# TensorE's order at the end of a product network: two transposes moved amid the last full tile's finish, a joint double sum split by columns into three

## Chip, cores and metric

The kernel runs on one core of one Trainium2 chip. The metric is the device time of one execution in microseconds. The core's engines work side by side: TensorE (matmuls and transposes into PSUM), VectorE and ScalarE (copies and pointwise work), GpSimd (here it issues the gathers), SyncE (here it issues single row loads).

## What is computed

For 2048 samples, 26 embedding rows of 64 numbers each are read from tables in HBM. From them come a linear layer and, for each of 256 outputs, the length of a weighted sum of the rows; both go through a small hidden layer. In the reference, cut to what matters:

```
emb = tables[jnp.arange(N_FEAT)[None, :], inputs]          # 2048 x 26 x 64
flat = emb.reshape(B, N_FEAT * EMBED)
lz = flat @ lin_w + lin_b                                  # 2048 x 256
delta = jnp.einsum('bfe,of->boe', emb, inner_w)
lp = jnp.sqrt(jnp.sum(delta * delta, axis=-1))             # 2048 x 256
h = jax.nn.relu(jnp.concatenate([lz, lp], axis=1) @ w1 + b1)   # 2048 x 32
return jax.nn.sigmoid(h @ w2 + b2)                         # 2048 x 1
```

All of it is in float32.

## The kernel before

The kernel has two rewritings. The linear layer and its part of w1 are folded into one matrix per feature ahead of the tiles (`fold`, L296 to L302), so that the linear part of the hidden layer is a sum over features. The squared length is written as a double sum over pairs of features: for each sample the 26 x 26 products of its rows (the gram matrix) are summed with the weights `ww`, the products of inner_w's rows with themselves.

The samples form 16 tiles of 128. Tiles 0 to 14 are units 0 to 14. Tile 15 is cut into two small units, 15 (`FULL`) and 16 (`FINAL`), of 64 samples each, which share one buffer of pairs and one finish. Buffers of embeddings, turned data and pairs alternate between two.

GpSimd issues the gathers of all units in order (L252), 26 for a full unit and 12 for a small one; one gather fetches 128 rows. The first block of a small unit has a short chunk whose rows SyncE loads one by one (L209, `short`). Each unit's features lie in four blocks, k = 0 to 3. For each unit TensorE runs these functions, in an order written out by hand:

- `turn(u, k)` (L304 to L322) waits for the block's gathers and for the copy of the block ahead of it, and transposes the block into the one bank `turned`. ScalarE copies blocks 0 and 2 to `xt`, VectorE blocks 1 and 3 (`keep_turned`, L392; lines L397, L400 to L402).
- `linear(u, k)` (L324 to L335) adds the block's part of the hidden layer in `head`. It has no wait of its own.
- gram (L344 to L358, in `products`): steps of 16 samples for each half, two in a small unit and four in a full one, into two alternating banks. ScalarE and VectorE each copy half of every step to `pairs` (`keep_pairs`, L404; line L414).
- `finish(t)` (L362 to L379): the double sum (L368), 2 halves of the outputs x 7 groups of pairs = 14 matmuls against 128x128 weights, which the trace shows as 28; then a wait for `lp`, 8 head matmuls as the trace counts them (L374); then a wait for `hid`, and the output (L378). Between them VectorE clips the sums (`square`, L544), ScalarE takes the root (`lp`, L460), and VectorE makes the hidden layer (`hid`, L553).

The order is turn 0, turn 1, linear 0, turn 2, linear 1, turn 3, gram, linear 2, linear 3, finish, for each unit; unit 15 has no finish, and tile 15 has its one after unit 16:

```
for u in range(FINAL + 1):
    turn(u, 0)
    products(u)
    if u != FULL:
        finish(min(u, FULL))
```

ScalarE's and VectorE's programs have fixed orders as well: copies of the unit's turned blocks, copies of its pairs step by step, then root, or clip and hidden layer. In `pairs` of tile 15, unit 15 has columns 0 to 63 and unit 16 columns 64 to 127, in each two halves of 32 samples. At the end ScalarE takes the sigmoid of all tiles (L463) and SyncE stores (L219).

Of the kernel before, what the change touches and what calls it, by code (L numbers as in the profile page):

```python
# [5 lines left out]
def product_network_kernel(  # L6
# [28 lines left out]

    B, F = r_inputs.shape
    _, V, E = tables.shape
    O = inner_w.shape[0]
    HID = w1.shape[1]
    P = 128  # L40
# [6 lines left out]
    L, Q = 4, 7  # L47
# [5 lines left out]
    STEP_B = QUAD * GROUPS  # L53
    STEPS = HB // STEP_B
    GRAMS = 2
    BUF = 2
# [4 lines left out]
    FULL = TILES - 1  # L61
    FINAL = FULL + 1
    FIRST_STEP = [u * STEPS for u in range(FULL + 1)] + [FULL * STEPS + SB // STEP_B, (FULL + 1) * STEPS]
# [4 lines left out]
    def is_small(u):  # L68
        return u >= FULL

    def blocks(u):
        return SMALL_BLOCKS if is_small(u) else BLOCKS

    def half(u):
        return SB if is_small(u) else HB
# [4 lines left out]
    def landed(u, k):  # L80

        return sum(16 * sum(not is_lent(v, c, h) for c in blocks(v)[k] for h in range(2))
                   for v in range(u % BUF, u + 1, BUF))
# [8 lines left out]
    with ctx:  # L92
        def sb(name, shape, dt=fp32):
            return ctx.enter_context(nc.sbuf_tensor(name, shape, dt))

        def sem(name):
            return ctx.enter_context(nc.semaphore(name))

        def bank(name):
            return ctx.enter_context(nc.psum_tensor(name, [P, BANK], fp32))  # L100
# [15 lines left out]
        pairs = [sb(f"pairs{s}", [P, Q, P]) for s in range(BUF)]  # L116
# [9 lines left out]
        ww = sb("ww", [P, Q, OH, P])  # L126
# [12 lines left out]
        sums = bank("sums")  # L139
# [31 lines left out]
        pairs_kept = [sem("pairs_kept_act"), sem("pairs_kept_dve")]  # L171
        square_done = sem("square_done")
# [83 lines left out]
        def in_half(x, t, h):  # L256

            if is_small(t):
                return x.rearrange("p (v h b) -> p h v b", v=2, h=2)[:, h, :, :]
            return x[:, h * HB:(h + 1) * HB]  # L260

        @block.tensor
        def _(pe):
            pe.wait_ge(ident_ready, 1)
            pe.wait_ge(inner_spread, 1)
            for oh in range(OH):
                last = nc.tensor.transpose(
                    gram[0][:, 0, oh * P:(oh + 1) * P],
                    inner_rows[:, oh, :, :].rearrange("p l f -> p (l f)"), ident[:, :])
            last.then_inc(outer_turned, 1)  # L270
            for q in range(Q):
                if q >= 2:
                    pe.wait_ge(ww_ready, q - 1)
                for oh in range(OH):
                    last = nc.tensor.transpose(
                        gram[1][:, q % 2, oh * P:(oh + 1) * P],
                        inner_cols[:, oh, q, :, :].rearrange("p l f -> p (l f)"), ident[:, :])
                last.then_inc(column_turned, 1)
            pe.wait_ge(small_loaded, 16 * 5)
            for oh in range(OH):  # L280
                last = nc.tensor.matmul(bias_ps, w1_sb[:, oh, :], lin_b_sb[:, oh:oh + 1],
                                        start=(oh == 0), stop=(oh == OH - 1))
# [3 lines left out]
            for i in range(LIN_BANKS):  # L286
                if i >= 2:
                    pe.wait_ge(linT_kept[i % 2], i // 2)
                for k in range(2 * i, min(2 * i + 2, FH)):
                    for oh in range(OH):  # L290
                        col = (k % 2 * OH + oh) * P
                        last = nc.tensor.transpose(gram[0][:, i % 2, col:col + P], lin_sb[:, k, oh::OH], ident[:, :])
                last.then_inc(lin_turned, 1)
            for i in range(LIN_BANKS):
                pe.wait_ge(linT_kept[i % 2], i // 2 + 1)
                for f in range(4 * i, min(4 * i + 4, F)):  # L296
                    bk, col = divmod(f, HALF_F)
                    for oh in range(OH):
                        last = nc.tensor.matmul(head[bk][:, col * HID:(col + 1) * HID],  # L299
                                                linT[:, f, oh, :, :].rearrange("p r e -> p (r e)"),  # L300
                                                w1_sb[:, oh, :], start=(oh == 0), stop=(oh == OH - 1))
            last.then_inc(fold_done, 1)  # L302

            def turn(u, k):  # L304
                s, n = u % BUF, u * NB + k
                pe.wait_ge(gathered[s][k], landed(u, k))
                if n >= 1:
                    pe.wait_ge(xt_kept[(k - 1) % 2], (n - 1) // 2 + 1)
                if u in LENT and LENT_C in blocks(u)[k]:
                    pe.wait_ge(lent_loaded[LENT.index(u)], P * 16)  # L310
                if is_small(u) and SHORT_C in blocks(u)[k]:
                    pe.wait_ge(short_loaded[u - FULL], 2 * SHORT_P * 16)
                for i, c in enumerate(blocks(u)[k]):
                    if is_small(u) and c == SHORT_C:
                        rows, src = SHORT_P, short[u - FULL][:, :, :]
                    elif u in LENT and c == LENT_C:
                        rows, src = P, lent[LENT.index(u)][:, :, :]
                    else:
                        rows, src = P, emb[s][:, c, :, :]
                    last = nc.tensor.transpose(turned[:, i * P:i * P + rows], src.rearrange("p h e -> p (h e)"),  # L320
                                               ident[0:rows, 0:rows])
                last.then_inc(tile_turned, 1)  # L322

            def linear(u, k):  # L324
                s, hb = u % BUF, half(u)
                b0 = SB if u == FINAL else 0
                if is_small(u):
                    features = [c * 4 + fq for c in blocks(u)[k] for fq in range(2 if c == SHORT_C else 4)]
                else:
                    features = [fh * FH + c for c in blocks(u)[k] for fh in range(2)]  # L330
                for f in features:
                    for h in range(2):
                        rows = slice(h * E, (h + 1) * E)
                        nc.tensor.matmul(head[h][0:HID, b0:b0 + hb], fold[rows, f, :], xt[s][rows, 0:hb, f],  # L334
                                         start=(k == 0 and f == features[0] and u < FINAL), stop=False)  # L335

            def products(u):
                s = u % BUF
                turn(u, 1)
                linear(u, 0)  # L340
                turn(u, 2)
                linear(u, 1)
                turn(u, 3)
                pe.wait_ge(xt_kept[1], (u + 1) * NB // 2)  # L344
                for step in range(half(u) // STEP_B):
                    n = FIRST_STEP[u] + step
                    if n >= GRAMS:
                        pe.wait_ge(pairs_kept[0], n - GRAMS + 1)
                        pe.wait_ge(pairs_kept[1], n - GRAMS + 1)
                    for g in range(GROUPS):  # L350
                        b0 = step * STEP_B + g * QUAD
                        for h in range(2):
                            rows = slice(h * E, (h + 1) * E)
                            last = nc.tensor.matmul(gram[n % GRAMS][:, h, g * K:(g + 1) * K],  # L354
                                                    xt[s][rows, b0:b0 + QUAD, :].rearrange("p b f -> p (b f)"),
                                                    xt[s][rows, b0:b0 + QUAD, 0:F],
                                                    start=True, stop=True)
                    last.then_inc(gram_done, 1)  # L358
                linear(u, 2)
                linear(u, 3)  # L360

            def finish(t):  # L362
                s = t % BUF
                pe.wait_ge(pairs_kept[0], (t + 1) * STEPS)
                pe.wait_ge(pairs_kept[1], (t + 1) * STEPS)
                for oh in range(OH):
                    for q in range(Q):
                        last = nc.tensor.matmul(sums[:, oh * P:(oh + 1) * P], ww[:, q, oh, :], pairs[s][:, q, :],  # L368
                                                start=(q == 0), stop=(q == Q - 1))
                last.then_inc(square_done, 1)  # L370
                pe.wait_ge(lp_ready, t + 1)
                for oh in range(OH):
                    for h in range(2):
                        last = nc.tensor.matmul(head[h][0:HID, 0:HB], w1_sb[:, OH + oh, :], in_half(lp[:, oh, :], t, h),  # L374
                                                start=False, stop=(oh == OH - 1))
                last.then_inc(hid_done, 1)
                pe.wait_ge(hid_ready, t + 1)
                nc.tensor.matmul(sums[:, y_col + t:y_col + t + 1], hid[:, :], w2_sb[:, :],  # L378
                                 start=True, stop=True).then_inc(y_done, 1)  # L379

            pe.wait_ge(pads_zero, 2)
            pe.wait_ge(fold_kept[0], 1)
            pe.wait_ge(fold_kept[1], 1)
            pe.wait_ge(ww_ready, Q)
            pe.wait_ge(bias_ready, 1)
            for u in range(FINAL + 1):
                turn(u, 0)
                products(u)
                if u != FULL:
                    finish(min(u, FULL))  # L390

        def keep_turned(copy, u, k):  # L392
            s, chunks = u % BUF, blocks(u)[k]
# [188 lines left out]
```

## Time and profile before

| what | value |
|---|---|
| median of 3 runs | 539.34 us (538.39 to 541.3) |
| profiled execution | 538.48 us |
| its span, first to last instruction | 536.6 us |
| mean granted TensorE clock | 0.723 of full speed |
| GpSimd busy | 389.9 us (73%) |
| TensorE matmuls busy | 359.4 us (67%) |
| TensorE weight loads busy | 311.9 us (58%) |
| VectorE, ScalarE busy | 180.5 us (34%), 171.3 us (32%) |

Busy shares are averages over the span; PE is TensorE's matmuls, PEld its weight loads, which overlap the matmuls. The ends of matmuls are modelled, so spacings between starts say more than durations. The granted clock is given as a share of 2.4 GHz, and 0.50 is 1.2 GHz.

### The profile page before, as it was taken

To read this page: it belongs to the slowest core of one execution; us is meant where nothing else is said; L and a number is where in the kernel's file an instruction comes from. 1 tells how busy PE (TensorE), PEld (TensorE's weight loads), DVE (VectorE), ACT (ScalarE), POOL (GpSimd) and SP (SyncE) were. 2 spreads that over 40 slices of the span, in tenths; PEclk is the share of its full clock that TensorE was granted. 3 is DMA by queue.
4 is the path that set the end of the run, shared out by engine and by line. 5 is a ranking of instruction groups with operands and counts; after the bars stand their busy time and mean duration, and the time that the engine had idled before them with its cause. 6 is when DMAs were issued, how large, how long until landed. Compare 5 with 4: busy or idle time off the path is not lost.

```text
span 536.6 us, 12002 instructions
## 1 busy us (share of the span) xinstructions
PE 359.4 (67%) x3759; PEld 311.9 (58%) x3759; DVE 180.5 (34%) x642; ACT 171.3 (32%) x584; POOL 389.9 (73%) x423
## 2 busy tenths in 40 slices
PE   1698777774964749477484955749487473954886
PEld 0498666673854638366383854638376362844675
DVE  4610436161512415143061613315152140613333
ACT  1211436151613405142051613305152240614334
POOL 6777777777777777777777777777777777777740
PEclk9999977786577855867567587855857685577758
DMA  9221222222121222222122222221212122221100
GB/s 166 28 29 26 30 29 28 27 28 29 28 27 29 29 28 27 29 28 29 27 30 27 28 28 28 29 28 28 29 28 28 27 29 27 29 28 28 28 20 2
DMA packets 21617, 16.48 MB, mean 31 GB/s; under 512 B 13314, under 2 KB 14978, under 8 KB 21554
## 3 DMA queue, kind: packets, MB, share of 16 engines
q0 software_dynamic: 13152, 13.49, 19.0%
q1 hardware_dynamic: 7744, 2.15, 2.2%
q8 instruction: 30, 0.49, 0.4%
q14 instruction: 33, 0.27, 0.2%
q10 hardware_dynamic: 658, 0.07, 0.1%
HBM read 15.68 MB, written 0.01 MB: 29 GB/s over the span
## 4 chain that ended last, share of the span: by engine, by line
POOL 68%; issue 22%; PE 5%; DVE 3%; ACT 1%; DMA 1%; DVEq 0%; ACTq 0%; POOLq 0%
POOL emb L252 67%; DVE pairs L414 2%; PE sums L368 1%; PE head L334 1%; PE gram L354 1%; PE turned L320 1%; ACT pairs L414 1%; POOL lent L252 1%; DMA emb<-in_L_rec_tables_dram,idx_row 1%; DMA idx_raw<-in_r_inputs_dram 0%; PE head L374 0%; DVE square L544 0%; ACT lp L460 0%; PE sums L378 0%; DVE xt L400 0%
## 5 line engine op out<-in xcount | busy, mean ns | idle before, releaser
L252 POOL DMA_INDIRECT emb<-in_L_rec_tables_dram,idx_row x384 | 362.8, 945 | 118.1 <-issue 116.8
L414 ACT COPY pairs<-gram 26x56 f32<-26x56 f32 (+1 forms) x512 | 122.6, 240 | 66.7 <-PE gram L354 59.8
L414 DVE COPY pairs<-gram 26x56 f32<-26x56 f32 (+1 forms) x512 | 127.8, 250 | 39.3 <-PE gram L354 31.1
L354 PE MATMUL gram<-xt 64*128 64x104 f32 x1024 | 102.1, 366 | 31.5 <-DVE pairs L414 23.1
L320 PE MATMUL turned<-ident,emb 128*128 128x128 f32 x204 | 52.7, 390 | 98.7 <-DMA emb<-in_L_rec_tables_dram,idx_row 84.4
L354 PEld LDWEIGHTS gram<-xt 64*128 64x128 f32 x1024 | 92.3, 268 | 41.5 <-ACT pairs L414 29.1
L334 PE MATMUL head<-xt,fold 64*32 64x64 f32 (+1 forms) x1768 | 101.8, 280 | 0.0
L334 PEld LDWEIGHTS head<-xt,fold 64*32 64x32 f32 x1768 | 89.9, 145 | 14.1 <-issue 14.0
L320 PEld LDWEIGHTS turned<-ident,emb 128*128 128x128 f32 x204 | 31.6, 190 | 109.1 <-DMA emb<-in_L_rec_tables_dram,idx_row 94.1
L397 ACT COPY xt<-turned 128x512 f32<-128x512 f32 x30 | 30.6, 1021 | 174.8 <-PE turned L320 174.8
L397 DVE COPY xt<-turned 128x512 f32<-128x512 f32 (+1 forms) x30 | 20.8, 695 | 192.0 <-PE turned L320 192.0
L368 PE MATMUL sums<-pairs,ww 128*128 128x128 f32 x448 | 57.5, 289 | 4.0 <-DVE pairs L414 3.7
L368 PEld LDWEIGHTS sums<-pairs,ww 128*128 128x128 f32 x448 | 54.9, 203 | 7.1 <-ACT pairs L414 7.1
L460 ACT ACTIVATE lp<-square 128x256 f32<-128x256 f32 x16 | 6.7, 416 | 70.3 <-DVE square L544 70.3
L252 POOL DMA_INDIRECT emb<-in_L_rec_tables_dram,small_row x24 | 22.7, 944 | 7.3 <-issue 7.3
L544 DVE TENSOR_SCALAR square<-sums 128x256 f32<-128x256 f32 x16 | 6.8, 424 | 60.4 <-PE sums L368 60.4
L299 PEld LDWEIGHTS head<-w_sb,linT 128*128 128x128 f32 x104 | 22.3, 333 | 0.0
L299 PE MATMUL head<-w_sb,linT 128*128 128x32 f32 x104 | 22.2, 400 | 0.0
L374 PE MATMUL head<-lp,w_sb 128*32 128x64 f32 x128 | 10.1, 222 | 15.4 <-ACT lp L460 15.4
L374 PEld LDWEIGHTS head<-lp,w_sb 128*32 128x32 f32 x128 | 7.6, 109 | 18.5 <-ACT lp L460 18.5
L553 DVE TENSOR_SCALAR hid<-head,hid_bias 32x64 f32<-32x64 f32 x32 | 7.4, 268 | 18.8 <-PE head L374 17.6
L378 PE MATMUL sums<-w_sb,hid 33*128 33x1 f32 x32 | 6.1, 257 | 8.9 <-DVE hid L553 8.9
(51 smaller groups left out, 62.6 us busy)
## 6 DMA issues: line engine op xcount, KB each, us to landing
emb<-in_L_rec_tables_dram,idx_row POOLq DMA_INDIRECT x384
lent<-in_L_rec_tables_dram SPq DMA_DIRECT2D x384, 0.2 KB
short<-in_L_rec_tables_dram SPq DMA_DIRECT2D x256, 0.2 KB
lin_sb<-in_L_rec_lin_w_dram SPq DMA_DIRECT2D x1, 1664.0 KB, 8.6
emb<-in_L_rec_tables_dram,small_row POOLq DMA_INDIRECT x24
idx_raw<-in_r_inputs_dram SPq DMA_DIRECT2D x4, 45.5 KB, 7.3
w_sb<-in_L_rec_w_dram ACTq DMA_DIRECT2D x1, 64.0 KB
small_raw<-in_r_inputs_dram SPq DMA_DIRECT2D x4, 13.0 KB, 2.7
```

The source lines that it names most:

```text
L252: nc.gpsimd.indirect_dma_start(dst[:, h, :], None, table_rows, bass.IndirectOffsetOnAxis(ap=idx, axis=0)).then_inc(gathered[s][k], 16)
L299: last = nc.tensor.matmul(head[bk][:, col * HID:(col + 1) * HID], linT[:, f, oh, :, :].rearrange("p r e -> p (r e)"), w1_sb[:, oh, :], sta ...
L320: last = nc.tensor.transpose(turned[:, i * P:i * P + rows], src.rearrange("p h e -> p (h e)"), ident[0:rows, 0:rows])
L334: nc.tensor.matmul(head[h][0:HID, b0:b0 + hb], fold[rows, f, :], xt[s][rows, 0:hb, f], start=(k == 0 and f == features[0] and u < FINAL), ...
L354: last = nc.tensor.matmul(gram[n % GRAMS][:, h, g * K:(g + 1) * K], xt[s][rows, b0:b0 + QUAD, :].rearrange("p b f -> p (b f)"), xt[s][rows ...
L368: last = nc.tensor.matmul(sums[:, oh * P:(oh + 1) * P], ww[:, q, oh, :], pairs[s][:, q, :], start=(q == 0), stop=(q == Q - 1))
L374: last = nc.tensor.matmul(head[h][0:HID, 0:HB], w1_sb[:, OH + oh, :], in_half(lp[:, oh, :], t, h), start=False, stop=(oh == OH - 1))
L397: return copy(dst[:, c0:c0 + n, :, :], turned[:, 0:n * P].rearrange("p (c v b) -> p c v b", v=2, b=HB))
L414: last = copy(dst[:, :, first:first + STEP_B - j:QUAD, :], src[j * SLOTS:j * SLOTS + F, :, :, j, l * Q:l * Q + nf])
L460: nc.scalar.activation(lp[:, :, :].rearrange("p h b -> p (h b)"), square[:, :, :].rearrange("p h b -> p (h b)"), ACT.Sqrt).then_inc(lp_rea ...
L544: nc.vector.tensor_scalar(square[:, :, :].rearrange("p h b -> p (h b)"), sums[:, 0:OH * P], 0.0, None, ALU.max).then_inc(square_kept, 1)
L553: last = nc.vector.tensor_scalar(in_half(hid[0:HID, :], t, h), src, hid_bias[:, :], 0.0, ALU.add, ALU.max)
```

## The change

The function `products` and `finish` are taken apart into `gram_steps`, `double_sum`, `head_rest` and `output`, and the order is written out anew. For units 0 to 13 it issues the same instructions in the same order. Turns 0 and 1 of unit 15 move from behind the output of tile 14: turn 0 ahead of its head matmuls, turn 1 between them and its output. The double sum of tile 15 was one of 28 matmuls (as the trace counts them) over 128 columns. It becomes three of 28: over columns 0 to 63 (unit 15) behind turn 0, turn 1 and linear 0 of unit 16; over the 32 columns of unit 16's first step and the 32 of its second, behind its gram and linear 3. Linear 2 of unit 16 goes behind the last of them, ahead of the head matmuls. The other engines' programs are unchanged.

```diff
-            def products(u):
+            def gram_steps(u):
                 s = u % BUF
-                turn(u, 1)
-                linear(u, 0)
-                turn(u, 2)
-                linear(u, 1)
-                turn(u, 3)
                 pe.wait_ge(xt_kept[1], (u + 1) * NB // 2)
...
-                linear(u, 2)
-                linear(u, 3)
-
-            def finish(t):
-                s = t % BUF
-                pe.wait_ge(pairs_kept[0], (t + 1) * STEPS)
-                pe.wait_ge(pairs_kept[1], (t + 1) * STEPS)
+
+            def double_sum(t, steps, cols):
+
+                pe.wait_ge(pairs_kept[0], steps)
+                pe.wait_ge(pairs_kept[1], steps)
                 for oh in range(OH):
                     for q in range(Q):
-                        last = nc.tensor.matmul(sums[:, oh * P:(oh + 1) * P], ww[:, q, oh, :], pairs[s][:, q, :],
-                                                start=(q == 0), stop=(q == Q - 1))
-                last.then_inc(square_done, 1)
+                        last = nc.tensor.matmul(cols(sums[:, oh * P:(oh + 1) * P]), ww[:, q, oh, :],
+                                                cols(pairs[t % BUF][:, q, :]), start=(q == 0), stop=(q == Q - 1))
+                return last
+
+            def head_rest(t):
                 pe.wait_ge(lp_ready, t + 1)
...
                 last.then_inc(hid_done, 1)
+
+            def output(t):
                 pe.wait_ge(hid_ready, t + 1)
...
+            def of_step(step):
+
+                return lambda x: x[:, P // 2:P].rearrange("p (h b) -> p h b", h=2)[:, :, step * STEP_B:(step + 1) * STEP_B]
...
-            for u in range(FINAL + 1):
-                turn(u, 0)
-                products(u)
-                if u != FULL:
-                    finish(min(u, FULL))
+            for u in range(FULL):
+                if u == 0:
+                    turn(u, 0)
+                    turn(u, 1)
+                    linear(u, 0)
+                turn(u, 2)
+                linear(u, 1)
+                turn(u, 3)
+                gram_steps(u)
+                linear(u, 2)
+                linear(u, 3)
+                double_sum(u, FIRST_STEP[u + 1], lambda x: x).then_inc(square_done, 1)
+                if u < FULL - 1:
+                    head_rest(u)
+                    output(u)
+                    turn(u + 1, 0)
+                    turn(u + 1, 1)
+                else:
+                    turn(FULL, 0)
+                    head_rest(u)
+                    turn(FULL, 1)
+                    output(u)
+                linear(u + 1, 0)
+            turn(FULL, 2)
+            linear(FULL, 1)
+            turn(FULL, 3)
+            gram_steps(FULL)
+            linear(FULL, 2)
+            linear(FULL, 3)
+            turn(FINAL, 0)
+            turn(FINAL, 1)
+            linear(FINAL, 0)
+            double_sum(FULL, FIRST_STEP[FINAL], lambda x: x[:, 0:P // 2])
+            turn(FINAL, 2)
+            linear(FINAL, 1)
+            turn(FINAL, 3)
+            gram_steps(FINAL)
+            linear(FINAL, 3)
+            double_sum(FULL, FIRST_STEP[FINAL] + 1, of_step(0))
+            double_sum(FULL, FIRST_STEP[FINAL] + 2, of_step(1)).then_inc(square_done, 1)
+            linear(FINAL, 2)
+            head_rest(FULL)
+            output(FULL)
```

## Rows read from the trace of the kernel before

**Rows 1.** The page: busy time of the engines, and the chain that ended last by line.
```profile
PE 359.4 (67%) x3759; PEld 311.9 (58%) x3759; DVE 180.5 (34%) x642; ACT 171.3 (32%) x584; POOL 389.9 (73%) x423
...
POOL emb L252 67%; DVE pairs L414 2%; PE sums L368 1%; PE head L334 1%; PE gram L354 1%; PE turned L320 1%; ACT pairs L414 1%; POOL lent L252 1%; DMA emb<-in_L_rec_tables_dram,idx_row 1%; DMA idx_raw<-in_r_inputs_dram 0%; PE head L374 0%; DVE square L544 0%; ACT lp L460 0%; PE sums L378 0%; DVE xt L400 0%
```

**Rows 2.** Transfers: chain's last landing (start, us); timeline of issues (start, us, engine).
```profile
484.05 2.73 DMA emb<-in_L_rec_tables_dram,idx_row
...
498.08 1.04 SPq L209 DMA_DIRECT2D short<-in_L_rec_tables_dram  x3
...
501.53 0.94 POOL L252 DMA_INDIRECT emb<-in_L_rec_tables_dram,small_row  x1 [0.30 <-issue]
...
516.51 0.94 POOL L252 DMA_INDIRECT emb<-in_L_rec_tables_dram,small_row  x1 [0.30 <-issue]
```

**Rows 3.** Timeline, tile 14's finish and unit 15's start.
```profile
500.43 3.36 PE L368 MATMUL sums<-pairs,ww 128*128 128x128 f32 x28 [0.23 <-DVE pairs L414]
...
504.29 0.42 ACT L460 ACTIVATE lp<-square 128x256 f32<-128x256 f32 x1 [4.38 <-DVE square L544]
...
504.75 0.63 PE L374 MATMUL head<-lp,w_sb 128*32 128x64 f32 x8 [0.96 <-ACT lp L460]
...
505.95 0.38 PE L378 MATMUL sums<-w_sb,hid 33*128 33x1 f32 x2 [0.56 <-DVE hid L553]
...
506.19 0.25 PE L320 MATMUL turned<-ident,short 64*128 64x64 f32 x1
...
507.96 0.88 PE L334 MATMUL head<-xt,fold 64*32 64x32 f32 x24
```

**Rows 4.** Timeline, gram of unit 15 to the head matmuls of tile 15.
```profile
511.36 3.75 PE L354 MATMUL gram<-xt 64*128 64x104 f32 x32 [0.46 <-DVE xt L400]
...
513.52 4.22 DVE L414 COPY pairs<-gram 26x56 f32<-26x56 f32 x16 [2.21 <-PE gram L354]
...
515.04 1.56 PE L334 MATMUL head<-xt,fold 64*32 64x32 f32 x48
...
519.62 0.66 PE L320 MATMUL turned<-ident,emb 128*128 128x128 f32 x2
...
522.19 3.75 PE L354 MATMUL gram<-xt 64*128 64x104 f32 x32 [0.46 <-DVE xt L400]
...
524.28 4.22 DVE L414 COPY pairs<-gram 26x56 f32<-26x56 f32 x16 [2.14 <-PE gram L354]
...
528.65 3.36 PE L368 MATMUL sums<-pairs,ww 128*128 128x128 f32 x28 [1.22 <-DVE pairs L414]
...
532.97 0.63 PE L374 MATMUL head<-lp,w_sb 128*32 128x64 f32 x8 [0.96 <-ACT lp L460]
```

**Rows 5.** Timeline of the fold ahead of the tiles.
```profile
28.21 22.23 PE L299 MATMUL head<-w_sb,linT 128*128 128x32 f32 x104
```

**Rows 6.** TensorE by stretch: from:to, length, busy (x), clock, DMA share, GB/s.
```profile
28.21:50.44 22.23, 22.23 (x105) 1.00 0.21 28
475.01:475.67 0.66, 0.65 (x5) 1.00 0.05 7
51.21:52.30 1.09, 1.08 (x4) 1.00 0.23 31
...
490.55:492.59 2.04, 2.04 (x32) 1.00 0.13 33
506.82:527.30 20.48, 18.10 (x284) 0.50 0.08 18
...
527.30:536.60 9.30, 4.50 (x44) 1.00 0.02 3
```

**Rows 7.** The double sum's own instructions by stretch: PE busy, PEld busy, clock, DMA, GB/s.
```profile
339.53:342.95 3.42, 3.42 (x16) 3.42 (x17) 0.51 0.23 29
...
500.43:503.79 3.36, 3.36 (x28) 3.17 (x28) 1.00 0.15 29
```

## Prediction, made before the changed kernel was built or run

> **What bounds the kernel now.** I read the busy times first: GpSimd leads with 73%, and the chain that ended last is its gathers for 67% of the span [rows 1]. The change doesn't touch them. So I looked for the place where the chain leaves GpSimd. It leaves at 484.05 with a gather that lands 2.73 us after its issue [rows 2], and from there TensorE, ScalarE and VectorE carry the end. The last gather of all is issued at 516.51, so it lands near 519.2, and 17 us of the span remain. Everything the change moves lies between 500 and 536.6 us. For units 0 to 13 the new loop issues the same instructions in the same order; the waits on GpSimd's and SyncE's side and the programs of the other engines are the same text.
>
> The stretch was read in order of time. After the double sum of tile 14 (28 matmuls, 500.43 to 503.79), TensorE waits for the square root, runs 8 head matmuls, waits for the hidden layer, runs the output pair at 505.95, and only then turns unit 15, from 506.19 [rows 3]. Units 15 and 16, each half of tile 15, then run one after the other: turns, linear, gram at 511.36 and 522.19, copies of the pairs, and one joint double sum at 528.65, the end of which (532.01) is followed by 4.6 us of square, root, head, output and store [rows 4].
>
> **Part 1: unit 15's first two turns go amid the finish of tile 14.** Turn 0 needs only gathered data and the bank, so it starts behind the double sum near 503.7. The head matmuls stay at 504.75, since they wait for the root (504.29 + 0.42) [rows 3]. ScalarE copies turn 0 right behind the root, until about 505.2, so turn 1 goes at about 505.3 and still ends before the output pair, which stays at 505.95. The linear group then starts at about 506.2, not 507.96 [rows 3]: **-1.75 us**. Cover: unit 15's last gather is issued at 501.53 and lands near 504.3; SyncE's last row load is issued by 499.1 [rows 2]. Neither is late. Unit 15 shifts as a whole: gram at 509.6, VectorE's copies done at 516.0 rather than 517.74, and the point where turn 2 of unit 16 stood, at 519.62, comes to 517.9 [rows 4]. Block 2 of unit 16 is issued two gathers before the last, near 514.0, and lands at about 516.8, which is not late either.
>
> **Part 2: what a part of the double sum costs.** The old joint sum is 28 matmuls of 128 columns against 128x128 weights. The new one is three times 28, with the same 84 weight loads in all, moving 64, 32 and 32 columns. No row has 128x128 weights with 64 columns; one has 32: the fold at the start, 104 matmuls in 22.2 us, 214 ns each [rows 5]. Its clock reads 1.00 there, but that early the column can't be trusted: four transposes at 51.21 take 1.09 us under the same 1.00, while four take 0.66 us at 475.01 [rows 6]. So the fold ran at the lower level (1.2 GHz). The comparison is then the double sum of 128 columns at the lower level: 16 matmuls in 3.42 us, 214 ns each [rows 7]. **The same weights cost the same with 32 columns as with 128**: the pace is that of the weight loads, and TensorE's weight queue is as busy as the matmuls (17 and 16 in that row). At the upper level (2.4 GHz) 28 take 3.36 us, 120 ns each with the drain, some 3.2 us without it [rows 7]. I take 3.2 us for any part at the upper level and 28 x 214 ns = 6.0 us at the lower. The bounds: a cost that goes with the columns (half and a quarter of 3.36 us: 1.7 and 0.85 us) below, 6.0 us above.
>
> The Trainium skill, "TensorE: Matmul & The Clock Gate", section "Back-to-back issue gap", gives the isolated gap as the moving columns over the clock plus 2.5 ns, under a floor of some 25 ns; by it a part would be an estimated 0.8 us or less, and the rival below called "columns" would be the case. The fold's row speaks against that here.
>
> **The clock.** From 506.82 to 527.30 it stood at 0.50, and at 1.00 from 527.30 to the end [rows 6]; it rose there after gram and linear work that ran nearly without a gap from 522.19, and it had fallen at 506.82 after the short pieces and waits between 503.8 and 506.8. The new part one starts in the middle of the low stretch, at 517.9. The fold shows what narrow matmuls do: 22 us without a pause, and it didn't leave the lower level. So I take part one at the lower level (6.0), part two at the upper (3.2), since it follows gram and linear as the old sum did, and part three at the lower again (6.0), as narrow work has replaced the wide work that held the clock up.
>
> The Trainium skill, same page, section "Part 1: The HAM clock gate (the "warmup" mystery)", says that the throttled clock is the default and that activity releases it. By that alone the parts, which leave no gap, would run at the upper level, which is the rival "upper" below. The fold's row doesn't agree.
>
> **Part 3: the new end.** Turn 2 of unit 16 waits behind part one: 517.9 + 6.0 = 523.9 (before 519.62). Its gram follows 2.57 us later (519.62 to 522.19) [rows 4], at 526.4. Copies of the pairs run from gram + 2.09, and their first half ends at gram + 4.2. TensorE itself is through with gram at + 3.7 (511.36 to 515.04), and with the 16 matmuls of linear block 3 at + 4.2. Part two starts at gram + 4.3 = 530.7. Parts two and three: 3.2 + 6.0, to 539.9; the copies, done at gram + 6.3 = 532.7, are hidden. Linear block 2 (32 matmuls, about 1.05 us) fills the 0.96 us that TensorE waits for square and root (532.01 to 532.97) [rows 4] and adds 0.1. The tail of 4.6 us gets 0.5 for 8 head and 2 output matmuls at the lower level. End: 545.1, against 536.6: **+8.5 us**. As terms: -1.75, + 6.0 for part one, and for the rest 4.3 + 9.2 + 5.2 = 18.7 us from gram to the end where it was 14.4 (522.19 to 536.6), + 4.3.
>
> The profiled execution took 538.48 us, 1.9 over its span, and the median of the runs is 539.34. 538.48 + 8.5 gives **547.0 us**.
>
> **Rivals.**
> - *Upper*: weight loads bind, but the clock holds at 1.00 through all three parts. For it: double sums ran at 1.00 in rows 7. Against it: the fold. Part one ends at 521.1, gram starts at 523.6 and takes 2.04 us rather than 3.75 [rows 6], so part two starts at about gram + 3.4 = 527.0; 6.4 us of parts and 4.7 of tail end at 538.1, +1.5: 540.0 us. It would measure as no change.
> - *All lower*: part two at 6.0 as well. End at 530.7 + 12.0 + 5.3 = 548.0, +11.4: 549.9 us. It is the upper part of the forecast's own case.
> - *Columns*, the other side: the cost goes with the moving columns. Part one takes 1.7 us, so gram of unit 16 starts at 522.1; part two hides behind the copies of the second half (done at 528.4), part three takes 0.85 and ends at 529.4; with 4.7 of tail 534.1, -2.5: 536.0 us. It decides from the point where part one costs less than part 1 of the change gives back, 1.75 us, or 63 ns for each matmul. Against it stands the equality of rows 5 and 7.
> - *No gain from the turns*: if turn 1 slips behind the output pair, the -1.75 us is lost and the forecast is 548.8.
>
> **How the numbers follow.** About 0.5%, 2.7 us, is what a measurement of this kernel can tell from no change. Weight loads bind and at least one part runs at the lower level: 0.79, from 542 to 550. Upper: 0.11. Columns: 0.06. Something not seen: 0.04. The range takes in the upper case and the all-lower case with the lost turn gain: 539.5 to 550.5. Faster by over 0.5%: 0.05 (columns at its full size). Within: 0.14. Slower: 0.81.
>
> **What would show it.** Right: the matmuls of a part spaced about 114 ns at clock 1.00 and 214 at 0.50, whether 64 or 32 columns move; linear block 0 of unit 15 starting 1.7 us earlier; gram of unit 16 starting 4 us later; part two starting before the last copies end, with nothing to wait for. Wrong: parts of under 2 us at 1.00 (columns); the clock at 1.00 from 517 on (upper); a wait between parts two and three for the copies, which would mean that the parts are short. The forecast falls if the fold's 214 ns had another cause than its weights.

## The result, and the profile after

The changed kernel took 549.52 us (median of 6 executions, 547.7 to 550.21), the kernel before 539.06 us beside it: ratio 1.0167, 95% interval 1.0147 to 1.0187. It is slower by 1.7%; the medians stand 10.5 us or 1.9% apart, so one or two tenths of a per cent between the ratios below mean little. 547.0 was predicted. The profiled execution took 550.21 us with a span of 548.4, 11.8 us more than before.

The page's busy times and its chain by line show GpSimd unchanged at 390 us and 13 us more of TensorE. The double sum's line alone has 73.0 us of matmuls where it had 57.5, and its share of the chain rose from 1% to 4%:

```profile
PE 372.4 (68%) x3815; PEld 325.9 (59%) x3815; DVE 180.6 (33%) x642; ACT 172.0 (31%) x584; POOL 389.7 (71%) x423
...
POOL emb L252 66%; PE sums L361 4%; PE gram L349 2%; PE head L334 2%; ACT pairs L453 1%; PE turned L320 1%; POOL lent L252 1%; DMA emb<-in_L_rec_tables_dram,idx_row 0%; DMA idx_raw<-in_r_inputs_dram 0%; DVE pairs L453 0%; PE head L369 0%; PE sums L375 0%; DVE xt L439 0%; DVE hid L592 0%; DVE square L583 0%
```

L361 is the double sum (L368 before): 504 instructions instead of 448, so 56 more. Below, a matmul is called narrow when it moves 64 columns or fewer against 128x128 weights, and wide when it moves 128. The timeline of TensorE and the copies, changed kernel, answers to [rows 3, 4]:

```profile
501.32 3.57 PE L361 MATMUL sums<-pairs,ww 128*128 128x128 f32 x28
...
505.86 0.63 PE L369 MATMUL head<-lp,w_sb 128*32 128x64 f32 x8 [0.51 <-ACT lp L499]
...
506.48 0.41 PE L320 MATMUL turned<-ident,emb 128*128 128x128 f32 x2
...
507.05 0.38 PE L375 MATMUL sums<-w_sb,hid 33*128 33x1 f32 x2 [0.17 <-DVE hid L592]
...
507.36 0.85 PE L334 MATMUL head<-xt,fold 64*32 64x32 f32 x24
...
510.47 3.75 PE L349 MATMUL gram<-xt 64*128 64x104 f32 x32 [0.46 <-DVE xt L439]
...
518.43 5.90 PE L361 MATMUL sums<-pairs,ww 128*128 128x64 f32 x28
...
524.12 0.63 PE L320 MATMUL turned<-ident,emb 128*128 128x128 f32 x2
...
526.66 3.75 PE L349 MATMUL gram<-xt 64*128 64x104 f32 x32 [0.46 <-DVE xt L439]
...
528.75 4.19 DVE L453 COPY pairs<-gram 26x56 f32<-26x56 f32 x16 [2.14 <-PE gram L349]
...
530.98 12.12 PE L361 MATMUL sums<-pairs,ww 128*128 128x32 f32 x56
543.03 1.11 PE L334 MATMUL head<-xt,fold 64*32 64x32 f32 x32
...
544.07 1.06 PE L369 MATMUL head<-lp,w_sb 128*32 128x64 f32 x8
```

Read it as differences. Turn 1 of unit 15 now stands between head and output, and linear 0 of unit 15 starts 6.0 us after the double sum's start, where it took 7.5 [rows 3]. Part one occupies 5.7 us (518.43 to 524.12) in front of turn 2. Parts two and three run as one block of 56 matmuls with no wait between them: it starts 2.0 us ahead of the end of the copies (528.75 + 4.19 = 532.94) and ends 10.2 us behind it. TensorE waits for nobody there; it is the chain.

The clock by stretch (columns as in [rows 6]):

```profile
515.42:518.84 3.42, 2.28 (x42) 1.00 0.13 28
518.84:536.60 17.76, 17.30 (x137) 0.50 0.01 2
536.60:548.40 11.80, 9.11 (x73) 0.50 0.01 1
```

In the kernel before it rose at 527.30 and carried the double sum [rows 6]. Here it stays at 0.50 from 518.84 to the end, while TensorE is 97% busy for the first 17.8 us of it, with gram and linear matmuls among the narrow ones.

**Where the 11.8 us went.** The double sum of tile 14 starts 0.9 us later, which lies ahead of the change. From its start to linear 0: -1.5. From linear 0 to where turn 2 of unit 16 stood: -0.6 (11.07 against 11.66, part of it at 1.00). Part one: +5.7. From turn 2 to gram: 2.54, as before. From gram to the end of the span: 21.7 against 14.4, +7.3. Together +11.8.

### The profile page after: what moved, and what is told of

Its sections match the earlier page's. It is cut to its first block, busy times and chain, and to the rows that moved or that the text cites. A ratio compares the mean times of both kernels' runs of the same rounds, so it can differ in the third digit from the quotient of the medians.

```text
span 548.4 us, 12116 instructions
## 1 busy us (share of the span) xinstructions
PE 372.4 (68%) x3815; PEld 325.9 (59%) x3815; DVE 180.6 (33%) x642; ACT 172.0 (31%) x584; POOL 389.7 (71%) x423
## 4 chain that ended last, share of the span: by engine, by line
POOL 66%; issue 22%; PE 9%; DMA 1%; ACT 1%; DVE 1%; DVEq 0%; ACTq 0%; POOLq 0%
POOL emb L252 66%; PE sums L361 4%; PE gram L349 2%; PE head L334 2%; ACT pairs L453 1%; PE turned L320 1%; POOL lent L252 1%; DMA emb<-in_L_rec_tables_dram,idx_row 0%; DMA idx_raw<-in_r_inputs_dram 0%; DVE pairs L453 0%; PE head L369 0%; PE sums L375 0%; DVE xt L439 0%; DVE hid L592 0%; DVE square L583 0%
## 5 line engine op out<-in xcount | busy, mean ns | idle before, releaser
L349 PE MATMUL gram<-xt 64*128 64x104 f32 x1024 | 104.4, 372 | 29.8 <-DVE pairs L453 21.3
L320 PE MATMUL turned<-ident,emb 128*128 128x128 f32 x204 | 51.4, 382 | 100.9 <-DMA emb<-in_L_rec_tables_dram,idx_row 87.0
L349 PEld LDWEIGHTS gram<-xt 64*128 64x128 f32 x1024 | 94.6, 275 | 40.1 <-ACT pairs L453 27.6
L361 PE MATMUL sums<-pairs,ww 128*128 128x128 f32 (+2 forms) x504 | 73.0, 311 | 3.3 <-DVE pairs L453 3.3
L361 PEld LDWEIGHTS sums<-pairs,ww 128*128 128x128 f32 x504 | 70.3, 227 | 6.7 <-ACT pairs L453 6.5
L299 PE MATMUL head<-w_sb,linT 128*128 128x32 f32 x104 | 19.4, 367 | 0.0
L299 PEld LDWEIGHTS head<-w_sb,linT 128*128 128x128 f32 x104 | 19.4, 295 | 0.0
```

Of the source, the lines that this page charges most:

```text
L361: last = nc.tensor.matmul(cols(sums[:, oh * P:(oh + 1) * P]), ww[:, q, oh, :], cols(pairs[t % BUF][:, q, :]), start=(q == 0), stop=(q == Q ...
```

## The experiments

The kernel before ran beside each group of experiments on the same chip: 541.22 us beside the turns alone, the split alone, two parts and the wide variant; 539.88 beside the runs without part one, with part one late, by columns and with the first filler; 540.21 beside the last three. Ratios are to these, and kernels that ran beside different runs of the kernel before are compared by their ratios.

**The turns alone.** The tail of units 15 and 16 is the old one:

```diff
             linear(FINAL, 0)
-            double_sum(FULL, FIRST_STEP[FINAL], lambda x: x[:, 0:P // 2])
             turn(FINAL, 2)
...
+            linear(FINAL, 2)
             linear(FINAL, 3)
-            double_sum(FULL, FIRST_STEP[FINAL] + 1, of_step(0))
-            double_sum(FULL, FIRST_STEP[FINAL] + 2, of_step(1)).then_inc(square_done, 1)
-            linear(FINAL, 2)
+            double_sum(FULL, FIRST_STEP[FINAL] + 2, lambda x: x).then_inc(square_done, 1)
```

> Only the two turns of unit 15 move; units 15 and 16 and the joint double sum of 128 columns are as in the kernel before. Theory (loss from the parts' weight loads): linear 0 of unit 15 starts 6.0 us after the double sum of tile 14 as in the changed kernel (7.5 before), and the time is 1.5 us under the kernel before, some 537.5 us. Rival (the turns give nothing, since ScalarE's copy of turn 0 or the last gather holds a later step): 539.0 us, as before.

Measured: 537.9 us, ratio 0.9951 (0.9932 to 0.997). The timeline of TensorE:

```profile
500.20 3.36 PE L361 MATMUL sums<-pairs,ww 128*128 128x128 f32 x28 [0.53 <-DVE pairs L451]
...
519.93 3.75 PE L349 MATMUL gram<-xt 64*128 64x104 f32 x32 [0.46 <-DVE xt L437]
...
526.39 3.36 PE L361 MATMUL sums<-pairs,ww 128*128 128x128 f32 x28 [1.23 <-DVE pairs L451]
```

Gram of unit 16 starts 19.7 us behind the double sum of tile 14 (21.8 in [rows 3, 4]). This part of the change is a gain, and it reaches the end. The kernel ran once more, beside the fillers below.

> The turns-alone kernel once more, beside the two with fillers on the same chip. Expected: ratio to before 0.995, as in its first run.

Measured: 539.06 us, ratio 0.9967 (0.995 to 0.9984), somewhat less than the first time, with overlapping intervals. In that profile the joint sum took longer than the 3.36 us above:

```profile
527.40 4.99 PE L361 MATMUL sums<-pairs,ww 128*128 128x128 f32 x28 [1.25 <-DVE pairs L451]
```

The clock by stretch says why: it fell within the sum, after a stretch in which TensorE had waited for the copies.

```profile
524.64:528.06 3.42, 2.17 (x56) 1.00 0.00 0
528.06:531.47 3.41, 3.41 (x19) 0.50 0.02 5
531.47:534.88 3.41, 1.89 (x18) 1.00 0.00 0
```

Two executions of the same program differ by 1.6 us in one sum, of a spread of 2.5 us between its 12 executions here (537.81 to 540.33). So no single profile settles an effect of 1 us in this stretch.

**The split alone.** The turns of unit 15 go back behind the output:

```diff
-                if u < FULL - 1:
-                    head_rest(u)
-                    output(u)
-                    turn(u + 1, 0)
-                    turn(u + 1, 1)
-                else:
-                    turn(FULL, 0)
-                    head_rest(u)
-                    turn(FULL, 1)
-                    output(u)
+                head_rest(u)
+                output(u)
+                turn(u + 1, 0)
+                turn(u + 1, 1)
```

> The changed kernel with unit 15's turns back behind the output of tile 14. Theory: the split alone costs all of the loss and the gain of the turns on top, 549.5 + 1.5 = 551 us. Rival (the turns themselves disturb): 549.5 us or less.

Measured: 551.65 us, ratio 1.0187 (1.0157 to 1.0218), against 1.0167 for the whole change. All of the loss is in the split. The turns on top of it gain 0.2%, and as the intervals overlap, that can't be told from nothing, nor from the 0.3 to 0.5% that they gave alone.

**Two parts instead of three.**

```diff
-            double_sum(FULL, FIRST_STEP[FINAL] + 1, of_step(0))
-            double_sum(FULL, FIRST_STEP[FINAL] + 2, of_step(1)).then_inc(square_done, 1)
+            double_sum(FULL, FIRST_STEP[FINAL] + 2, lambda x: x[:, P // 2:P]).then_inc(square_done, 1)
```

> The changed kernel with parts two and three made one part of 64 columns, which must wait for the last copies. Theory (28 weight loads for each part, whatever it moves): one part of 6.0 us less at the lower clock, and the last part starts at gram + 6.3 instead of gram + 4.3, so 4.0 us less, some 545.5 us; the one part of 64 columns takes 6.0 us at 0.50 or 3.2 at 1.00, as each of 32 does. Rival (cost by columns): 2 x 32 columns cost what 64 cost, and the later start makes it 2 us slower than the changed kernel, 551.5 us.

Measured: 546.79 us, ratio 1.0105 (1.0076 to 1.0134), 0.6% or 3.3 us under the changed kernel (4.0 were expected), not over it.

```profile
533.39 6.21 PE L361 MATMUL sums<-pairs,ww 128*128 128x64 f32 x28 [2.10 <-DVE pairs L452]
```

One part of 64 columns takes 6.2 us, two of 32 took 12.1. Waiting 2.1 us for the last copies was cheaper than starting on half of them.

**Three parts, all of 128 columns.** The first two sums are thrown away, and only the third counts. The fourth argument is new: the tile whose pairs are read (its two lines in the helper are not shown).

```diff
-            double_sum(FULL, FIRST_STEP[FINAL], lambda x: x[:, 0:P // 2])
+            double_sum(FULL, FIRST_STEP[FINAL], lambda x: x)
...
-            double_sum(FULL, FIRST_STEP[FINAL] + 1, of_step(0))
-            double_sum(FULL, FIRST_STEP[FINAL] + 2, of_step(1)).then_inc(square_done, 1)
+            double_sum(FULL, FIRST_STEP[FINAL] + 1, lambda x: x, FULL - 1)
+            double_sum(FULL, FIRST_STEP[FINAL] + 2, lambda x: x).then_inc(square_done, 1)
```

> The changed kernel with three double sums of all 128 columns: the first two are thrown away (the first reads columns of tile 13 beside unit 15's, the second tile 14's pairs), the third is the joint sum, behind all copies. TensorE moves three times the columns of the changed kernel. Theory (loads set the pace, and narrow moving work keeps the clock low): the same 84 loads, but the clock rises in the first and stays up, parts of 3.2 to 4.5 us; some 542 us, 7 under the changed kernel. Rival A (loads alone, the clock has other causes): 549.5 us. Rival B (cost by columns): over 549.5 us, by up to 10 us.

Measured: 541.81 us, ratio 1.0017 (0.9999 to 1.0036), 1.5% or 8 us under the changed kernel while it moves three times the columns. Its timeline:

```profile
518.35 5.02 PE L361 MATMUL sums<-pairs,ww 128*128 128x128 f32 x28
...
525.32 2.04 PE L349 MATMUL gram<-xt 64*128 64x104 f32 x32 [0.46 <-DVE xt L439]
...
528.74 6.49 PE L361 MATMUL sums<-pairs,ww 128*128 128x128 f32 x56 [0.83 <-DVE pairs L453]
```

and its clock:

```profile
518.77:522.19 3.42, 3.42 (x18) 0.50 0.02 5
522.19:539.25 17.06, 13.72 (x192) 1.00 0.01 1
```

The clock fell where it fell in the changed kernel, and within the wide first part it came back; within the narrow one there it didn't. The last 56 matmuls took 6.49 us instead of 12.12. Both kernels issue the same number of instructions here, so the steps can be set side by side, from start to start: part one 0.8 us less in the wide variant, turn 2 to gram 0.4, gram to part two 0.9, parts two and three 5.6, and from there to the end 0.6. These are 8.4 of the 8.5 us between the two spans, each in a step that stood at 0.50 in one and, wholly or in part, at 1.00 in the other. Against the turns alone (0.9951) the changed kernel loses 2.2%. Of that, 1.5% goes with the clock; the 0.7% that the wide variant still loses is what the extra loads cost where the clock came back.

**Without part one.** The line of part one is taken out, which leaves unit 15's 64 columns out of the sums.

> The changed kernel without part one of the double sum: unit 15's 64 columns are left out of the sums. Theory (28 loads on the path, at the pace of the clock's level): gram of unit 16 starts 5.9 us earlier and all behind it follows, 549.5 - 5.9 = 543.6 us; less, down to 541, if gram then falls into a stretch at 1.00. It is still 4 us or more over the turns-alone kernel (537.9), as two narrow parts stand where one wide one did. Rival (part one, ahead of turn 2, is the whole loss and parts two and three are harmless): 538 us.

Measured: 544.46 us (540.92 to 546.35), ratio 1.0082 (1.0059 to 1.0105), 0.85% or 4.6 us under the changed kernel (5.9 were expected), and still 1.3% over the turns alone. Parts two and three are not harmless. The profiled execution is the fastest of them; its last part of the double sum and its clock:

```profile
524.28 9.51 PE L361 MATMUL sums<-pairs,ww 128*128 128x32 f32 x56
```

```profile
516.91:523.73 6.82, 6.36 (x89) 0.50 0.03 7
523.73:527.15 3.42, 3.42 (x42) 1.00 0.00 0
527.15:539.10 11.95, 9.25 (x74) 0.50 0.01 2
```

Here part two got the upper level that I had predicted for it, and the clock fell again within the 56 narrow matmuls. The other executions were up to 5.4 us slower, and their clock in this stretch is not known.

**Part one late.** The line of part one goes from ahead of turn 2 to behind linear 3.

> The changed kernel with part one moved from ahead of turn 2 of unit 16 to behind its gram and linear 3, so that turn 2, the copies and gram come 5.9 us earlier and the three parts stand one behind the other. Theory (TensorE carries all three, and has no idle time on either side that a part could fill): same as the changed kernel, 549 us, give or take 1. Rival (the place is the loss: part one delays gram): 543.6 us.

Measured: 550.68 us, ratio 1.0196 (1.017 to 1.0222), no better than the changed kernel's 1.0167. The three parts stand in a row, without a wait, for 84 loads:

```profile
524.91 18.13 PE L361 MATMUL sums<-pairs,ww 128*128 128x64 f32 x84
```

The place of part one is not the loss. TensorE carries all three wherever they stand.

**The price by columns.** The kernel before with throwaway matmuls against the double sum's weights:

```diff
+            MEASURE = {2: 128, 3: 64, 4: 32, 5: 8, 7: 128, 8: 64, 9: 32, 10: 8}
...
+                if u in MEASURE:
+                    n = MEASURE[u]
+                    for i in range(28):
+                        nc.tensor.matmul(sums[:, 0:n], ww[:, i % Q, 0, :], pairs[u % BUF][:, i % Q, 0:n],
+                                         start=True, stop=True)
```

> The kernel before, with 28 throwaway matmuls (56 in the trace) against the double sum's own 128x128 weights behind the finish of eight tiles, where GpSimd's gathers set the pace: 128 columns behind tiles 2 and 7, 64 behind 3 and 8, 32 behind 4 and 9, 8 behind 5 and 10. Theory (loads): the starts of all stand 114 ns apart at a granted clock of 1.00 and 214 at 0.50, whatever the columns; and with 128 columns the clock rises or stays up, with 32 and 8 it doesn't rise. Rival (columns): 57, 28 and 25 ns or less at 1.00 for 64, 32 and 8.

Measured, the throwaway matmuls alone by stretch (PE busy, PEld busy, clock, DMA, GB/s). The pairs of rows, in order, move 128, 64, 32 and 8 columns; the row behind them is the second burst of 128:

```profile
124.34:127.75 3.41, 3.41 (x18) 3.41 (x17) 0.50 0.25 31
127.75:132.10 4.35, 4.35 (x40) 4.23 (x38) 1.00 0.19 27
156.32:158.40 2.08, 2.08 (x19) 2.08 (x19) 1.00 0.18 27
158.47:166.60 8.13, 8.13 (x39) 7.94 (x38) 0.50 0.21 28
350.85:353.03 2.18, 2.18 (x20) 2.18 (x20) 1.00 0.29 34
353.03:361.00 7.97, 7.97 (x39) 7.87 (x38) 0.50 0.20 26
385.29:387.17 1.88, 1.88 (x17) 1.88 (x17) 1.00 0.14 19
387.17:395.60 8.43, 8.43 (x41) 8.43 (x40) 0.50 0.21 31
284.82:291.30 6.48, 6.48 (x56) 6.33 (x56) 1.00 0.24 28
```

Divide length by count: 109 to 116 ns at 1.00, whatever the width, and 204 to 208 at 0.50 for 64, 32 and 8 columns. The counts take in matmuls that straddle an edge (two of the 18 in the first row, which makes 213 ns for 128 columns); from start to start the median is 112 and 213 ns for all four widths. PEld, the weight loads, is busy throughout. Eight columns cost what 128 cost. And the two bursts of 128 ended at 1.00. One kept that level throughout; the other began at 1.00, fell 0.3 us later, at 124.34, and came back at 127.75, still within the burst. All six narrow ones, three of which stand here, began at 1.00, fell to 0.50 and ended there. The fold in the changed kernel's own trace, 104 matmuls of 32 columns from 27.66 to 47.1, says the same:

```profile
23.91:30.73 6.82, 5.68 (x44) 1.00 0.19 26
30.73:47.50 16.77, 16.38 (x78) 0.50 0.21 29
```

Its starts stand 112 ns apart up to 30.73 and 213 behind it. That settles what the prediction had to infer for the kernel before, where the clock column can't be relied on so early: the fold's 214 ns are the lower level. This kernel took 541.59 us in one execution, as the bursts hide beside the gathers.

**Fillers of wide work.** Since the clock had fallen in waits and over narrow work, the turns-alone kernel was given throwaway matmuls of 128 columns in a wait:

```diff
+            def fill(n):
+                for _ in range(n):
+                    nc.tensor.matmul(sums[:, 0:P], ww[:, 0, 0, :], ww[:, 0, 1, :], start=True, stop=True)
...
             turn(FINAL, 0)
+            fill(4)
             turn(FINAL, 1)
```

> The turns-alone kernel with 4 throwaway matmuls (8 in the trace) of 128 columns ahead of turn 1 of unit 16, where TensorE waits 1.1 us for ScalarE's copies. Theory (wide work fills the wait and the clock, which fell at 517.2 in the turns-alone kernel, stays at 1.00 over gram of unit 16): gram's first step ends 0.85 us earlier, the copies with it, some 537.0 us against 537.9. Rival (the clock falls anyway, or turn 1 is late behind the filler where the clock is low): 537.9 to 538.6.

Measured: 537.76 us, ratio 0.9951 (0.9932 to 0.9971), where the turns alone, which did not run beside it, had 0.9951 and 0.9967: no gain to be seen. The timeline of the profiled execution shows both halves of why:

```profile
520.85 2.04 PE L349 MATMUL gram<-xt 64*128 64x104 f32 x32 [0.47 <-DVE xt L442]
...
526.38 4.76 PE L361 MATMUL sums<-pairs,ww 128*128 128x128 f32 x28 [2.04 <-DVE pairs L456]
```

Gram ran at the upper level as expected. But a faster gram waits longer for the copies (2.04 us instead of 1.2), the clock fell in that stretch (at 525.89, until 529.30), and the sum paid 1.4 us for it. There the gain was given back at the next step. So a second filler, `fill(6)` ahead of the joint sum, was tried with the first and alone.

> The turns-alone kernel with throwaway matmuls of 128 columns in two waits: 4 (8 in the trace) ahead of turn 1 of unit 16, and 6 (12 in the trace) ahead of the joint double sum, where TensorE stood idle for 2.04 us in the run with the first filler alone and the clock then fell within the double sum (4.76 us instead of 3.36). Theory: with both waits filled the clock stays at 1.00 from gram of unit 16 through the double sum, and the 0.85 us that gram gave arrive at the end: 1 us under the turns-alone kernel of the same call, ratio to before 0.993. Rival (the filler delays the sum where the clock is low, or the clock falls all the same): no faster than the turns alone, 0.995 or more.

> The turns-alone kernel with the second filler only. Theory: the clock at the double sum is 1.00 there without a filler in most executions, so nothing is gained, and where gram ran at 0.50 the wait is 1.2 us and 12 matmuls at 0.50 take 2.6: 0 to 1.4 us over the turns-alone kernel. Rival (the last wait alone is what makes the turns-alone kernel's slower executions): 1 us under it.

Measured: both 537.67 us, ratio 0.9937 (0.9916 to 0.9959); the last alone 537.94 us, ratio 0.9937 (0.9913 to 0.9962); the turns alone beside them 0.9967. The intervals of the ratios overlap. But the medians are 1.1 to 1.4 us under the turns alone, and no execution with the last filler (14, at most 538.73 us) took as long as the median of the turns alone (539.06, of 12). So a gain of about 1 us from the last filler is likely, and the rival of its expectation was nearer than the theory, 0 to 1.4 us slower. How it comes about isn't shown. In the profiles of both, the joint sum ran at the upper level, in 3.29 us, but without a filler it did so too in one of two profiles. With both fillers the expected ratio, 0.993, came, but its theory did not hold in the execution profiled: turn 3 waited for the last gather, the first sign that GpSimd's gathers would soon set the pace here, and the clock was at 0.50 over gram all the same:

```profile
521.12 0.47 PE L320 MATMUL turned<-ident,emb 128*128 128x128 f32 x1 [0.78 <-DMA emb<-in_L_rec_tables_dram,small_row]
522.05 3.75 PE L349 MATMUL gram<-xt 64*128 64x104 f32 x32 [0.46 <-DVE xt L443]
```

## Why the prediction was right, and the term that was too small

- **Unit 15's turns, -1.75 us**: right, with -1.5 in the changed kernel, whose double sum of tile 14 took 0.2 us longer. The profile of the turns alone has linear 0 start 1.7 us earlier behind the double sum, and its time is 0.5% (0.3% the second time) under before.
- **A part costs 28 weight loads, whatever it moves**: right, and it is what decided: 84 loads where the old joint sum had 28 (the prediction's "the same 84 weight loads in all" is a slip). The fold's row against the double sum's [rows 5, 7] gave it; the measured 112 and 213 ns for 8 to 128 columns confirm it. The Trainium skill, "TensorE: Matmul & The Clock Gate", section "Back-to-back issue gap", has the isolated gap shrink with the columns, and says itself that this leaves the weight load out and under-counts for few columns. The trace agrees with the second: where each matmul brings its own 128x128 load in float32, the gap is 112 ns with 8 columns.
- **Part one at the lower level, 6.0 us**: 5.7 measured, the first of it at 1.00. Gram of unit 16 came at 526.66 for a predicted 526.4, which is luck in part: the whole end started 0.9 us later than before, and 0.6 us that nobody had predicted were gained ahead of part one.
- **Part two can start at gram + 4.3**: 4.32 measured, no wait for the copies.
- **Part two at the upper level, 3.2 us**: this step missed. I argued that it follows gram and linear "as the old sum did". It ran at 0.50, and the two parts took 12.05 us for 9.2 expected. That is nearly all by which the term from gram to the end, +4.3, was too small: it measured +7.3. The whole sum, +8.5 us, was short of the 11.8 by 3.3; the rest is the later start ahead of the change, partly made up by small gains. The profiled execution was the case that I had called "all lower", 549.9 us. What I left out is that only 16 linear matmuls, not 48, stand between gram and part two, and that part two is itself narrow; in the kernel before the clock rose at 527.30, within the 48 [rows 4, 6]. That this is the cause isn't shown: without part one, with the same 16, part two did get the upper level in the one execution profiled, and one program's clock fell at different points in two executions (the turns alone).
- **Narrow work does not bring the clock back**: so it was in every trace here, over the parts of the double sum, the six narrow bursts of the measuring kernel and the fold, and the wide variant shows it from the other side. The Trainium skill, same page, Part 1, has activity release the throttle. In the wide bursts the trace agrees; here TensorE was 97% busy for 17.8 us at 0.50, and there it doesn't.
- **Rivals**: "columns" is ruled out by the measuring kernel, "upper" by the clock of the changed kernel, at 0.50 from 518.84 on, and by its six executions, all of 547.7 us or more; that the place of part one was the loss, a rival raised only for the experiments, is ruled out by moving it.

## What to carry to other kernels

Splitting a matmul by its moving columns so that a piece can start early repeats every weight load, and where the loads set the pace each piece costs as much as the whole; read that from a row with the same weights and few columns before counting any overlap as gain. Price such a piece at both clock levels, and ask what its narrowness does to the level of what follows. Of the change here keep only the two turns moved into the waits of the finish, 0.3 to 0.5% faster than before. When in doubt about an effect of 1 us, count executions, not profiles.

## What was not expected of the hardware

Going by the work alone, nobody would expect that the wide variant, with three times the columns of the changed kernel and two of its three sums thrown away, was 8 us faster; once the changed kernel's clock was known, its expectation had it so. And a step that ran faster (gram in 2.04 instead of 3.75 us) left a longer wait, in which the clock fell for the next: 4.76 us for a sum that takes 3.36.
